# Attention and routed experts on one core: sums in two banks and turned by VectorE, stage A two blocks ahead, two buffers for values

**Trace summary.** How to read it: one execution, slowest core, us unless ns; L and a number is a source line. 1 busy time by engine, 2 the same in 40 slices (tenths; PEclk the granted TensorE clock), 3 DMA queues, 4 the chain that set the end, 5 groups by cost and what they waited for, 6 DMA issues and landing times.

```text
span 1928.3 us, 34263 instructions
## 1 busy us (share of the span) xinstructions
PE 1761.3 (91%) x11023; PEld 979.5 (51%) x11024; DVE 665.1 (34%) x1500; ACT 1175.6 (61%) x1444; POOL 431.8 (22%) x260
## 2 busy tenths in 40 slices
PE   6949999999999999999999999999987999999950
PEld 5822222222222222222222388888876787888840
DVE  5832222222222222222222344434462333333335
ACT  2339999999999999999999823332321222222210
POOL 5335000000000000000000051111157956465027
PEclk9979999999999999999999999999998999999985
DMA  7898433424334242342423020000004223122014
GB/s 193 294 204 254 63 57 40 65 32 65 52 45 64 33 65 48 49 63 34 65 45 64 12 77 12 11 11 11 11 15 147 88 87 135 50 91 88 28 46 144
DMA packets 136996, 142.41 MB, mean 74 GB/s; under 512 B 77024, under 2 KB 111456, under 8 KB 132960
## 3 DMA queue, kind: packets, MB, share of 16 engines
q1 hardware_dynamic: 123392, 102.20, 26.2%
q0 software_dynamic: 11248, 39.16, 6.2%
q10 hardware_dynamic: 2320, 0.57, 0.2%
HBM read 99.50 MB, written 42.40 MB: 74 GB/s over the span
## 4 chain that ended last, share of the span: by engine, by line
PE 79%; SPq 5%; POOL 4%; DMA 3%; DVE 3%; ACT 3%; issue 3%; ACTq 0%; DVEq 0%; POOLq 0%
PE psum L1443 23%; PE psum L1427 19%; PE psum L1530 18%; PE psum L1541 9%; PE psum L1550 3%; ACT probs L866 3%; POOL y_rows L793 2%; SPq L575 2%; DMA x_stage<-sorted_x_d 2%; POOL sorted_x_d L767 2%; PE psum L1352 1%; PE psum L1490 1%; PE psum L1456 1%; PE psum L1485 1%; PE psum L1365 1%
## 5 line engine op out<-in xcount | busy, mean ns | idle before, releaser
L866 ACT ACTIVATE probs<-psum 128x1024 f32<-128x1024 f32 x1024 | 946.4, 1108 | 59.4 <-DVE psum L1088 36.3
L1443 PE MATMUL psum<-probs,v_stack 128*32 128x512 f32 x4096 | 546.5, 606 | 0.5 <-ACT probs L866 0.5
L1427 PE MATMUL psum<-q_stack,k_stack 64*128 64x512 f32 x2048 | 458.7, 491 | 19.6 <-ACT probs L866 14.8
L1427 PEld LDWEIGHTS psum<-q_stack,k_stack 64*128 64x128 f32 x2048 | 186.8, 184 | 547.7 <-ACT probs L866 519.4
L1088 DVE TENSOR_TENSOR psum<-psum,band 128x256 f32<-128x256 f32 (+3 forms) x608 | 217.0, 359 | 651.0 <-PE psum L1427 635.1
L1530 PE MATMUL psum<-w_parts,xt_hi 128*128 (+1 forms) x1088 | 352.0, 405 | 9.4 <-issue 5.8
L891 ACT ACTIVATE hidden<-psum 128x512 f32<-128x512 f32 x136 | 81.3, 598 | 323.7 <-PE psum L1530 323.7
L1530 PEld LDWEIGHTS psum<-w_parts,xt_hi 128*128 128x128 f32 x1088 | 202.7, 190 | 61.5 <-issue 17.7
L1530 PE MATMUL psum<-w_parts,xt_lo 128*128 (+1 forms) x544 | 216.7, 398 | 0.0
L734 POOL TENSOR_TENSOR x_res<-x_res,bo_row 128x1024 f32<-128x1024 f32 x8 | 19.2, 2395 | 868.2 <-DMA x_res<-in_L_attn_hidden_states 868.2
L1541 PE MATMUL psum<-w_parts,ht_hi 128*128 (+1 forms) x1088 | 203.3, 288 | 6.8 <-issue 3.4
(11 more groups left out here) (182 smaller groups left out, 1038.7 us busy)
## 6 DMA issues: line engine op xcount, KB each, us to landing
w_raw<-in_L_ffn_W POOLq DMA_DIRECT2D x24, 1024.0 KB, 7.8
k_stack<-k_d SPq DMA_DIRECT2D x64, 256.0 KB
q_stack<-q_d SPq DMA_DIRECT2D x64, 128.0 KB
k_stack<-k_d SPq DMA_DIRECT2D x64, 128.0 KB
k_stack<-far_d SPq DMA_DIRECT2D x64, 112.0 KB
sorted_x_d<-zeros SPq DMA_DIRECT2D x1, 5120.0 KB, 38.9
x_stage<-sorted_x_d SPq DMA_DIRECT2D x37, 128.0 KB, 2.0
sorted_y_d<-y_sb SPq DMA_DIRECT2D x36, 128.0 KB, 1.7
```

The costliest lines, as they stand in the source:

```text
L866: nc.scalar.activation(probs[:, at:at + 2, :], score_buf[BUF[n]], ACT.Exp).then_inc(exp_done, 1)
L1427: last = mm(buf[:, slot, :], k_stack[par][group, kc * P:(kc + 1) * P], q_stack[par][group, at:at + BLK], start=True, stop=True)
L1443: last = mm(p_acc[VCOLS * qb:VCOLS * (qb + 1), :], v_stack[b][:, kc, :], probs[:, c % RING * QB + 2 * half + slot, :], start=kc == 0, stop ...
```

**Old kernel.**

| what | value |
|---|---|
| profiled execution | 1930.43 us, its span 1928.3 us |
| span busy: PE / ACT / DVE / POOL | 91% / 61% / 34% / 22% |
| attention, about 150 to 1085 us: ACT and PE busy in 400 to 600 us | 195.45 and 196.77 us |
| starts of the up projection (L1530) of two shared tiles with stage A beside them | 1397.46 and 1407.85 us |
| last router step (L1495) ends | 1415.1 us |
| scatters of x1 (L767), first start and last start | 1438.46 and 1476.55 us |
| first up projection of a routed tile: start, length | 1484.21 us, 8.36 us |
| up projection of a shared tile | 5.59 us |
| transposes of the sums (L1456, 128) on PE: busy, and idle ahead of them for the copy (L1102) | 21.0 us and 6.6 us |
| DMA engines busy, 50 to 100 us and 100 to 150 us | 86% and 100% |
| DMA queue of instructions (q8, q14) | 36 packets, 0.47 MB |

**Reference program.**

```python
# x: (2, 2048, 256), 16 heads of 16, 8 experts, inner size 1024, all float32
q, k, v = (shape(x @ W + b) for W, b in ((Wq, bq), (Wk, bk), (Wv, bv)))
scores = einsum('bhqd,bhkd->bhqk', q * 0.25, k) + 8.0 * rel_bias[bucket]
ctx = einsum('bhqk,bhkd->bhqd', softmax(scores), v)
x = layernorm(x + ctx @ Wo + bo)
geglu = lambda x, w1, w2, w3: gelu(x @ w1) * (x @ w2) @ w3
idx = argmax(x @ Wg, axis=-1)                     # one expert of 8 per row
y = geglu(x, w1s, w2s, w3s)                       # shared expert, all rows
y = y + sum(where(idx == e, geglu(x, W1[e], W2[e], W3[e]), 0) for e in range(8))
out = layernorm(x + y)
```

**Patch.**

- A unit's sums go to bank 7 (batch 0) or bank 6 (batch 1). VectorE turns the bank in squares of 32x32 with one instruction, and the reciprocal and the product read that tile. TensorE's transposes and the copy are gone. Turning in squares puts another row on each partition: rows of a tile are now `g * 512 + t * 32 + p` for group g of partitions, so x is loaded and the output stored with four transfers of 32 partitions for each block.
- Stage A of blocks 0 and 1 is done in the last head, and then that of block n+2 beside the tiles of block n. The loops over the blocks of the shared expert are unrolled, as is the first head. x1 is written where it stays, and the context is read where it lies, so GpSimd's copies of both are gone.
- The routing is cut in more pieces, beside tiles 24 to 27; the first routed tile is transposed ahead of the last shared tile's down projection.
- Values have two buffers in the projections.

```diff
-FIRST_A = {KC + 2: CTX_T[0], KC + 3: CTX_T[1], KC + 4: PROJECT[0], KC + 5: PROJECT[1], KC + 8: "normalise",
-           KC + 9: X1_T[0], KC + 10: X1_T[1], KC + 11: ROUTER}
+EARLY_A = 2
+FIRST_A = {KC + 3: [(0, CTX_T[0])], KC + 4: [(0, CTX_T[1])], KC + 5: [(0, PROJECT[0])], KC + 6: [(0, PROJECT[1])],
+           KC + 8: [(0, "normalise"), (0, X1_T[0])], KC + 9: [(0, X1_T[1]), (0, ROUTER)],
+           KC + 10: [(1, CTX_T[0])], KC + 11: [(1, CTX_T[1])], KC + 12: [(1, PROJECT[0])], KC + 13: [(1, PROJECT[1])],
+           KC + 15: [(1, "normalise"), (1, X1_T[0]), (1, X1_T[1]), (1, ROUTER)]}
...
+    by_group = lambda ap, a, g: ap.rearrange("b (g t p) c -> b g p t c", g=QB, p=VCOLS)[a // QB, g, :, a % QB * JB:a % QB * JB + JB, :]
...
-        p_acc, p_ctx = psum[:, 6, :], psum[:, 7, :]
+        p_acc = [psum[:, 7, :], psum[:, 6, :]]
         a_bank = psum[:, 7, :]
...
-            late = []
+        LATE = ("turn_sums", "context")
+
+        def steps(first, last):
+
+
+
             for c in range(BATCH * KC):
...
-                late = [("context", c // KC)] if c % KC == KC - 1 else []
-            yield from late
+                if last:
+                    yield from (("stage_a", step) for step in FIRST_A.get(c, ()))
+                b, kc = divmod(c, KC)
+                if kc < len(LATE) and (b or not first):
+                    yield LATE[kc], b - 1
+            if last:
+                for what in LATE:
+                    yield what, BATCH - 1
...
             load_x(0)
...
-                load_x_res(a)
+            for a in range(NBLK):
+                if a:
+                    sp.wait_ge(a_out, a * A_STEPS - A_STEPS + PROJECT[1] + 1)
+                if a == EARLY_A:
+                    sp.wait_ge(av_done, HEADS * BATCH * KC + CREDIT_AV)
+                for g in range(QB):
+                    sp.dma_start(x_res_of(a)[g * VCOLS:(g + 1) * VCOLS, :, :], by_group(x_in, a, g)).then_inc(x_res_loaded, 16)
...
-            split(1, 1, 2)
+                if a == EARLY_A - 1:
+                    pool.wait_ge(ctx_normed, BATCH * HEADS + 1)
+                    fetch(1, expert(0), 1)
+                if EARLY_A <= a < EARLY_A + 3:
+                    split(1, 1, a - EARLY_A)
...
             for e in range(1, EXPERTS):
...
                 dve.wait_ge(v_psum, t + 1)
-                dve.wait_ge(v_stored, (t + 1) * 16)
-                tt(v_blk[:, :, :], p_v.rearrange("p a (j c) -> p (a j) c", c=EMBD),
+                dve.wait_ge(v_stored[par], turn * 16 + 16)
+                tt(v_blk[par][:, :, :], p_v.rearrange("p a (j c) -> p (a j) c", c=EMBD),
                    bv_row[:, :].unsqueeze(1).to_broadcast([P, JB, EMBD]), ALU.add).then_inc(v_evac, 1)
...
                         first_stage_a(n)
-                    elif what == "sums" and n % KC == KC - 1:
-                        unit = h * BATCH + n // KC
-                        if last_turn and n == BATCH * KC - 1:
-                            low_x1(0, 0)
-                        dve.wait_ge(av_done, unit * KC + KC + CREDIT_AV)
-                        dve.wait_ge(ctx_psum, unit + 1)
-                        copy(acc_sb[:, :], p_acc).then_inc(acc_evac, 1)
+                    elif what == "turn_sums":
+                        if last_turn and n == BATCH - 1:
+                            low_x1(0)
+                        dve.wait_ge(av_done, (h * BATCH + n) * KC + KC + CREDIT_AV)
+                        nc.vector.transpose(sums_turned[:, :, :].rearrange("p t d -> p (t d)"), p_acc[n % BATCH]).then_inc(acc_turned, 1)
                     elif what == "context":
-                        b, unit = n, h * BATCH + n
-                        dve.wait_ge(ctx_psum, unit + 2)
-                        view = p_ctx.rearrange("p (j t d) -> p j t d", j=JB, d=VCOLS)
-                        nc.vector.reciprocal(recip[:, :, :], view[:, :, :, HEAD_DIM]).then_inc(recip_ready, 1)
+                        unit = h * BATCH + n
+                        dve.wait_ge(acc_turned, unit + 1)
+                        nc.vector.reciprocal(recip[:, :], sums_turned[:, :, HEAD_DIM]).then_inc(recip_ready, 1)
                         dve.wait_ge(recip_ready, unit + 1)
-                        rows = context[:, b * KC:(b + 1) * KC, bass.ds(h * HEAD_DIM, HEAD_DIM)]
-                        tt(rows.rearrange("p (t j) d -> p j t d", j=JB), view[:, :, :, 0:HEAD_DIM],
-                           recip[:, :, :].unsqueeze(3).to_broadcast([P, JB, QB, HEAD_DIM]), ALU.mult).then_inc(ctx_normed, 1)
+                        of = n % BATCH * KC
+                        tt(context[:, of:of + KC, bass.ds((h + n // BATCH) * HEAD_DIM, HEAD_DIM)], sums_turned[:, :, 0:HEAD_DIM],
+                           recip[:, :].unsqueeze(2).to_broadcast([P, KC, HEAD_DIM]), ALU.mult).then_inc(ctx_normed, 1)
...
                 elif k == "normalise":
-                    normalise(x1_blk, x1_ready, ln_a, a + 1, 0)
+                    normalise(x1_rows(a), x1_ready, ln_a, a + 1, 0)
...
-            def low_x1(n, j):
+            def low_x1(n):
+                a, j = divmod(n, JB)
                 dve.wait_ge(f_xt_hi, n + 1)
-                tt(xt_lo[:, :, :], x1_t[:, :, j * P:(j + 1) * P], xt_hi[:, :, :], ALU.subtract).then_inc(f_xt_lo, 1)
+                tt(xt_lo[:, :, :], x1_t[a % 2][:, :, j * P:(j + 1) * P], xt_hi[:, :, :], ALU.subtract).then_inc(f_xt_lo, 1)
...
+                    if turn_n % 2:
+                        yield
...
-            with dve.Fori(0, HEADS - 1) as h:
-                turn(h, False)
-            turn(HEADS - 1, True)
...
+            turn(0, True, False)
+            with dve.Fori(1, HEADS - 1) as h:
+                turn(h, False, False)
+            turn(HEADS - 1, False, True)
+            for n in range(TILES):
+                a, j = divmod(n, JB)
+                ahead = a + EARLY_A
+
+                def beside(at):
+                    if ahead < NBLK:
+                        a_evac(ahead, A_PLACES.get((j, at)))
+                    elif at != 1:
+                        next(routes, None)
+
+                def middle():
+                    beside(0)
+                    if n + 1 < TILES:
+                        low_x1(n + 1)
+                    else:
+                        low_x(TILES)
+                    if n:
+                        take_shared(n - 1)
+                    beside(1)
+
+                tile(n, middle, lambda: beside(2))
             def middle(t, first):
                 low_x(TILES + t + 1)
-                if not first:
+                if first:
+                    take_shared(TILES - 1)
+                else:
                     take_routed(t - 1)
...
-                    pe.wait_ge(acc_evac, h * BATCH + b + 1)
+                if kc == 0 and (not isinstance(h, int) or h):
+                    pe.wait_ge(acc_turned, h * BATCH + (b - 1))
                 for half in range(2):
                     for slot, (_, qb) in enumerate(UNIT_PAIRS[2 * kc + half][0]):
-                        last = mm(p_acc[VCOLS * qb:VCOLS * (qb + 1), :], v_stack[b][:, kc, :], probs[:, c % RING * QB + 2 * half + slot, :],
+                        last = mm(p_acc[b][VCOLS * qb:VCOLS * (qb + 1), :], v_stack[b][:, kc, :], probs[:, c % RING * QB + 2 * half + slot, :],
                                   start=kc == 0, stop=kc == KC - 1)
                 last.then_inc(av_done, 1)
                 return max(needs, waited)
-            def context_rows(h, b, waited):
-                unit = h * BATCH + b
-                pe.wait_ge(acc_evac, unit + 2)
-                pe.wait_ge(ctx_normed, unit + 1)
-                if isinstance(h, int) and b == BATCH - 1:
-                    pe.wait_ge(a_out, A_STEPS + 1)
-                for j in range(JB):
-                    part = slice(j * P, (j + 1) * P)
-                    last = nc.tensor.transpose(p_ctx[:, part], acc_sb[:, part], ident[:, :])
-                last.then_inc(ctx_psum, 1)
+            def first_stage_a(h, step, waited):
+                a, k = step
+                if k != "normalise":
+                    a_step(a, k)
                 return waited
-            def first_stage_a(h, k, waited):
-                if k != "normalise":
-                    a_step(0, k, staged=False)
-                return waited
-
...
+
+            def a_step(a, k):
                 if k == CTX_T[0]:
-                    if staged:
-                        pe.wait_ge(ctx_staged, a)
-                    else:
...
             pe.wait_ge(w_split, 1)
-            body(1, True, beside(1))
-            with pe.Fori(2, NBLK - 1) as a:
-                body(a, False, beside(a))
-            body(NBLK - 1, False, last_beside)
-            body(NBLK, False, lambda j, at: None)
-            down_proj(TILES - 1, 0)
+            for n in range(TILES):
+                a, j = divmod(n, JB)
+                ahead = a + EARLY_A
+
+                def beside(at):
+                    k = A_PLACES.get((j, at), "normalise")
```

(154 more changed lines are left out.)

123 lines of the change are left out of this document (48 added, 75 removed).

**Effect.** Run time went down by 1.9%.

The changed kernel takes 1897.81 us (median of four, 1897.34 to 1899.20); the kernel before took 1931.98 us on the same chip. The ratio is 0.9813, 95% interval 0.9801 to 0.9826: 34 us or 1.9% less. The forecast was 41 us less.

What follows compares the result with a forecast made beforehand. ScalarE was taken to set the pace in attention once the transposes left TensorE. Gains of 17 + 26 + 5 less costs of 6 and 1 gave 41 us, so 1931.6 becomes 1891 us, range 1875 to 1909.

Steps and rivals of the forecast that it cites:

- ScalarE's idle time is all that can be won in attention, 17 us: Attention: with transposes off TensorE, ScalarE sets the pace, so at most its idle time at unit boundaries is won, 17 us.
- 21.0 us of transposes beside 6.6 us of waiting: Attention: 128 transposes, 21.0 us of TensorE with 6.6 us of waiting for the copy, leave its queue for VectorE.
- The idle time after the last shared tile goes, with the clock's loss: 26 us: After the last shared tile: scatters end while shared tiles run, giving back about 21 us idle and 5 us lowered clock.
- The last router step was to come 40 us earlier: Shared tiles: with stage A two blocks ahead, the last router step comes four tiles earlier, some 40 us.
- Packed stage A in the last head costs 6 us: Last head: block 1's stage A moves there with its steps packed, adding 6 us of waits.
- Two buffers for values give 5 us: Projections: VectorE waited 17.9 us for the only values buffer; with DMA engines about full, two buffers give 5 us.
- The stores cost 1 us at the end: End of the kernel: output stores of 32 partitions add 1 us.
- The unrolled loops did not starve TensorE: Unrolled first head and 32 shared tiles: feared instruction starvation, about 1.5 us a tile, ending at 1940 us; slower given 0.04.

**Why the prediction's total came near, and where its terms were off.**

**What made the kernel faster.** The main cause is the boundary between units of attention. Before, ScalarE's exponentials stood idle 17.2 us between 300 and 1000 us, when TensorE waited for VectorE's copy of the sums and then transposed it. After, the idle time is 1.0 us (the exponentials of these 700 us, before and after: busy, mean ns of one, idle):

```profile
L866 ACT ACTIVATE probs<-psum 128x1024 f32<-128x1024 f32 x741 | 684.1, 1110 | 17.2 <-PE psum L1443 14.0 <-DVE psum L1088 2.1
```

```profile
L867 ACT ACTIVATE probs<-psum 128x1024 f32<-128x1024 f32 x763 | 700.9, 1138 | 1.0
```

Between 200 and 1000 us four windows of 200 us count 875 exponentials and not 851, and at some 0.92 us apart these 24 are 22 us. Further kernels were run beside the kernel before on two chips. On the first that one took 1935.1 us, and at the ratio of 0.9813 the changed kernel stands at 1898.9 us; on the second (one buffer for values, later fills) these are 1933.1 and 1896.9 us. Two banks and the turn on VectorE, put alone into the kernel before, took 16 us off (1935.1 to 1919.0 us). They do it together: with one bank, and the turning still on VectorE, the changed kernel took 1919.9 us, 21 us more, because TensorE waited up to 1.2 us for the bank at each boundary. The second bank with the transposes kept was not run.

**"ScalarE's idle time is all that can be won in attention, 17 us."** The mechanism was right, the term too small: 22 us between 200 and 1000 us, and about 25 us over the whole of attention. 17.2 us is the idle time of 700 us, and attention lasts some 950. Besides, an exponential took 0.923 us of busy time before and takes 0.919 (684.1 us for 741, 700.9 us for 763), so the idle time was not quite all. With two banks but the turn at the end of a unit, 6.7 us of idle stayed in these 700 us, most of it waiting for VectorE's band adds; with the turn one step later, behind them, it is 1.0 us. The prediction had not looked at that place, and no run moved the turn alone. It also set 21.0 us of transposes beside 6.6 us of waiting, and gave the credit to taking the transposes away. The run with one bank shows that in this kernel this won nothing by itself.

**"The idle time after the last shared tile goes, with the clock's loss: 26 us."** This step failed. From the start of shared tile 0 to the end the changed kernel is 24.0 us shorter (794.9 against 818.9 us), but 8 us of that is work that only moved into the last head: 16 us are won. TensorE still waits 10.2 us for the first routed tile, before 10.4 us, and from the start of the last shared up projection to that of the first routed one only 3.7 us were won. There were two mistakes. The last router step was to come 40 us earlier, but against the start of the last shared tile it came 28 us earlier (71 us ahead of it and not 43). And the time from that step to the first scatter was taken as fixed: it was 23 us (1415.1 to 1438.5) and became 43 us (1362.5 to 1405.8), as the routing was cut into more pieces with two places to a tile. With a third place for the pieces, and nothing else changed, the wait fell to 1.4 us and the kernel took 1883.6 us, 15 us less, of which 12 us lie behind the start of the shared tiles. What did come is the clock of the first routed tile: its up projection took 8.36 us, with the granted clock at 0.67 from 1480 to 1500 us, and takes 5.60 us at 1.00. The wait for the hot mask (the mask of each row's expert, with which TensorE counts the rows) came down too, from 6.6 to 0.7 us, but not by the step named: with stage A back at one block ahead that wait was gone as well.

The hot mask had come late for a reason that the prediction missed. In the trace of before, two of VectorE's operations with two inputs in SBUF took 3.70 and 4.15 us, in step with GpSimd's splitting of weights, and the reduction between them 0.42 us (start, length):

```profile
1416.08 3.66 POOL L694 TENSOR_TENSOR w_parts<-w_raw,one_col 128x2048 fp32r<-128x2048 f32 x1
1416.32 3.70 DVE L1212 TENSOR_TENSOR work<-work,ramp 128x256 f32<-128x256 f32 x1
1419.82 4.55 POOL L695 TENSOR_TENSOR w_parts<-w_raw,w_parts 128x2048 fp32r<-128x2048 f32 x1
1420.05 0.42 DVE L1213 TENSOR_REDUCE best<-work 128x32 f32<-128x256 f32 x1
1420.51 4.15 DVE L1214 TENSOR_TENSOR hot<-work,best 128x256 f32<-128x256 f32 x1
```

After, the splits stand blocks earlier and both operations take 0.42 us, and so they do with stage A one block ahead, where the splits stand as early. The Trainium skill, page "SBUF — State Buffer", section "SBUF: two separate sides", says that a VectorE operation with two SBUF inputs and a GpSimd operation that reads SBUF take a shared port pair in turn, each for its whole length. The trace agrees: 3.70 and 4.15 us beside 3.66 and 4.55 us.

**"Packed stage A in the last head costs 6 us."** Too small: about 14 us. With stage A one block ahead and its steps spread, shared tile 0 started 22.6 us sooner, of which some 8 us is work that only moved. TensorE's waits for the normalised rows, their transposes and what is made of these add to 7.6 us (4.4, 1.6, 0.8 and 0.8), and the granted clock stood at 0.67, 0.84 and 0.89 in the three stretches of 20 us from 1060 to 1120 us; in the run with spread steps it was 1.00 from 1040 to 1120 us. That run took 1893.3 us against 1898.9 us, with intervals that just overlap: stage A two blocks ahead, with the routing that came with it, won some 9 us from shared tile 0 on (17.3 us less the 8 that moved) and lost 14 ahead of it, and as built was no gain.

**"Two buffers for values give 5 us."** Near, by a way that the forecast did not see: with one buffer the changed kernel took 1900.0 us, 3 us more, which is not clear of the noise. The first exponential came 17 us sooner, but the second head's loads stood behind the zero fills, which held SyncE's queue 34 us, and TensorE waited 11.6 us for them, with a granted clock of 0.86 from 150 to 200 us. With the fills behind those loads that clock was 1.00 and the kernel took 1883.4 us, 13.5 us less.

**"The stores cost 1 us at the end."** From the last down projection to the end it was 67.3 us and is 68.1 us.

**The total** came near in part by luck. Read from the two traces, 6 us are won ahead of the second head (17.8 us less the wait of 11.6), about 25 us in attention (the stretch from the first exponential to shared tile 0 is 9.2 us longer, and holds that wait and the 22.6 us of the last head), 14 us are lost in the last head and 16 us won from shared tile 0 on, if the 8 us that only moved are left out of both: 33 us. The 25 and the 14 us are estimates by subtraction. The forecast had 5, 17, 6 lost and 25 (26 less the 1 us of the stores). The last head and the routing came out 17 us worse than forecast, attention 8 us better, and so 41 stood near 34.

The unrolled loops did not starve TensorE: the page of the changed kernel has 0.68 MB in the instruction queues for 0.47 MB, and the waits put down to issue are 6.5 us for its two projections, where they were 9.2 us.

**What to carry to other kernels.**

Where one engine hands a result over at the border of a loop, and the work is to move to another engine, give the result a second place with it: here the move with one bank won nothing in attention, and the move with two banks, put alone into the kernel before, won 16 us. Then look where the hand-over stands in the new engine's order, since the busiest engine may wait for what comes behind it. When a chain is moved ahead of its user, count the user's own gain against it and the chain's new length as well: here the chain that was cut into pieces beside other work grew from 23 to 43 us. Before a wait is put down to the length of a chain, compare the durations of its operations with others of their size: two of them took nine and ten times their usual time beside another engine's work. And if a stage starts sooner, look at which loads were hidden by its late start.

**What the runs showed of the hardware.**

TensorE's granted clock fell not only after one long pause but also where waits of about 1 us lay close together. In the last head of the changed kernel TensorE was busy 7.3 of the 10 us from 1060 us, with waits of 1.02, 0.85 and 0.78 us, at a granted clock of 0.83. From 1070 to 1080 us it was 0.50 (1.2 GHz) although TensorE was busy all of those 10 us, and in the next 10 us it was back at 0.98.

A DMA that writes 5 MB of zeros landed after 38.9 us. Its own issue took 0.42 us, but that of the fill behind it held SyncE's queue 33.7 us, and what stood behind that was issued only then.
